# Attention scores of a graph stack as fp32 products of each head's own 32 rows, in place of three products with a block-diagonal K

## The diff under test

Q and K are no longer split: ScalarE copies them from PSUM as fp32 (`qs`, `ks`), and VectorE's subtractions for their low parts, the DMAs, the block-diagonal tile and its zeroing are gone. The scores of a graph are eight fp32 products, one for each head, of 32 rows by 128 columns with 128 columns moving. They come in two halves of four: a half takes two of the four row groups of the array, one writing into the first bank and one into the second, and the second half waits until the first has finished. The heads stand in PSUM in another order (`slot`). The row maxima of a graph now wait for both halves. VectorE's small memsets after some waits (`wait_apart`) are plain waits now, and the output of `mix` has a tile of its own. The order strings of TensorE, ScalarE, VectorE, GpSimd and SyncE are new; TensorE's is shown.

```diff
--- before.py
+++ after.py
 TENSOR_ORDER = """
-    g_u5.5+0 m_x3t+1 c_y.1+3 g_a.0+1 g_a.1+1 m_x2t.0+2 m_x2t.1+2 g_turn.4+0 g_turn.5+0 c_out0.0+3 m_k.0+2
-    m_k.1+2 g_hu.0+1 c_out0.1+3 m_v.0+2 m_v.1+2 g_hu.1+1 m_q.0+2 m_q.1+2 g_r.0+1 c_x1t.0+3 g_r.1+1 c_x1t.1+3
-    m_score.0+2 m_score.1+2 g_v.0+1 g_z.0+1 m_score.2+2 m_score.3+2 g_v.1+1 c_h.0+3 c_h.1+3 g_u5.0+1
-    m_turn.0+2 m_turn.1+2 g_u5.1+1 m_mix.0+2 g_z.1+1 g_turn.0+1 c_h.2+3 m_score.4+2 c_h.3+3 m_score.5+2
-    g_a.2+1 m_turn.2+2 g_turn.1+1 c_s2+3 g_hu.2+1 g_a.3+1 m_turn.3+2 g_hu.3+1 m_mix.1+2 g_r.2+1 g_r.3+1
-    m_score.6+2 m_score.7+2 g_z.2+1 m_turn.4+2 g_v.2+1 m_turn.5+2 g_v.3+1 c_et+3 g_u5.2+1 m_mix.2+2 c_hp.0+3
-    g_u5.3+1 g_z.3+1 m_turn.6+2 m_turn.7+2 g_turn.2+1 c_hp.1+3 m_mix.3+2 g_turn.3+1 g_a.4+1 g_a.5+1
-    m_proj.0+2 m_proj.1+2 g_hu.4+1 g_hu.5+1 c_y.0+4 g_r.4+1 g_r.5+1 g_v.5+1 g_v.4+1 g_z.4+1 g_z.5+1 g_u5.4+1
+    m_x3t+1 g_a.0+1 c_out0.0+3 m_x2t.0+2 m_x2t.1+2 g_turn.4+0 c_out0.1+3 g_a.1+1 g_turn.5+0 m_k.0+2 m_k.1+2
+    m_v.0+2 m_v.1+2 m_q.0+2 m_q.1+2 g_hu.0+1 m_score.0+2 g_hu.1+1 m_score.1+2 c_x1t.0+3 c_x1t.1+3 g_r.0+1
+    g_r.1+1 m_score.2+2 g_v.0+1 m_score.3+2 g_z.0+1 g_v.1+1 m_turn.0+2 c_h.0+3 g_u5.0+1 m_turn.1+2 c_h.1+3
+    g_u5.1+1 m_mix.0+2 g_z.1+1 c_h.2+3 m_score.4+2 g_turn.0+1 m_score.5+2 c_h.3+3 g_turn.1+1 g_a.2+1
+    g_hu.2+1 g_a.3+1 g_hu.3+1 c_s2+3 m_turn.2+2 m_turn.3+2 g_r.2+1 m_mix.1+2 g_r.3+1 m_score.6+2 g_v.2+1
+    m_score.7+2 g_v.3+1 g_z.2+1 m_turn.4+2 g_u5.2+1 m_turn.5+2 c_et+3 g_u5.3+1 m_mix.2+2 g_z.3+1 c_hp.0+3
+    m_turn.6+2 m_turn.7+2 g_turn.2+1 c_hp.1+3 m_mix.3+2 g_a.4+1 g_turn.3+1 m_proj.0+2 c_y.0+4 m_proj.1+2
+    g_a.5+1 g_hu.4+1 g_hu.5+1 g_r.4+1 g_r.5+1 g_v.4+1 g_v.5+1 c_y.1+4 g_z.4+1 g_u5.4+1 g_u5.5+1 g_z.5+1
 """
...
-        k_both = sb("k_both", [128, 2, KB, G, N], F32R)
-        khi, klo = k_both[:, 0, :, :, :], k_both[:, 1, :, :, :]
-        kd_both = sb("kd_both", [128, 2, KB, HB, 2, N], F32R)
-        kd_hi, kd_lo = kd_both[:, 0, :, :, :, :], kd_both[:, 1, :, :, :, :]
+        qs = sb("qs", [128, KB, G, N])
+        ks = sb("ks", [128, KB, G, N])
+        ohi, olo = pair("o", [128, KB, G, N])
...
+        def slot(k_, h_):
+
+
+            return h_ % 2 * HB + h_ // 2 * KB + k_
...
-            def spread_k(g, pair_):
-
-                if pair_ == 0:
-                    if later(g):
-                        sp.wait_ge(sc_mm, scores(g, 0))
-                    else:
-                        sp.wait_ge(k_zeros, 1)
-                    sp.wait_ge(k_lo, KB * g + KB)
-                else:
-                    sp.wait_ge(sc_mm, scores(g, 2 * KB))
-                own = slice(2 * pair_, 2 * pair_ + 2)
-                src = k_both[:, :, :, :, :].rearrange("p s k g n -> p (s k) g n").bitcast(F32)
-                dst = kd_both[:, :, :, :, :, :].rearrange("p s k h g n -> p (s k) h g n").bitcast(F32)
-                for h in range(HB):
-                    r = slice(h * HD, h * HD + HD)
-                    sp.dma_start(dst[r, :, h, :, :], src[r, :, own, :]).then_inc(k_spread, 16)
...
             def x2_hi_part(g, k_):
                 act.wait_ge(x2t_mm, KB * g + k_ + 1)
                 if later(g):
+                    act.wait_ge(q_mm, KB * g)
+                act.activation(fhi[:, k_, :, :], feat(MP)[:, k_, :, :], ACT.Copy).then_inc(x2_hi, 1)
+
+            def k_copy(g, k_):
+                act.wait_ge(k_mm, KB * g + k_ + 1)
+                if later(g):
                     act.wait_ge(sc_mm, scores(g, 0))
-                act.activation(fhi[:, k_, :, :], feat(MP)[:, k_, :, :], ACT.Copy).then_inc(x2_hi, 1)
-
-            def k_hi_part(g, k_):
-                act.wait_ge(k_mm, KB * g + k_ + 1)
-                if later(g):
-                    act.wait_ge(proj_mm, 2 * g)
-                act.activation(khi[:, k_, :, :], feat(MP)[:, k_, :, :], ACT.Copy).then_inc(k_hi, 1)
+                act.activation(ks[:, k_, :, :], feat(MP)[:, k_, :, :], ACT.Copy).then_inc(k_copied, 1)
...
-            def q_hi_part(g, k_):
-                act.wait_ge(q_mm, KB * g + KB)
-                act.activation(fhi[:, k_, :, :], feat(MP)[:, k_, :, :], ACT.Copy).then_inc(q_hi, 1)
+            def q_copy(g, k_):
+                act.wait_ge(q_mm, KB * g + k_ + 1)
+                if later(g):
+                    act.wait_ge(sc_mm, scores(g, 0))
+                act.activation(qs[:, k_, :, :], feat(MP)[:, k_, :, :], ACT.Copy).then_inc(q_copied, 1)
...
             def o_hi_part(g, b):
                 act.wait_ge(o_mm, G * g + b + 1)
-                if b == 0:
-                    act.wait_ge(k_spread, 16 * HB * (2 * g + 2))
-                act.activation(khi[:, :, b, :], MP[:, 0, 0:KB * N].rearrange("p (k n) -> p k n", k=KB),
+                if b == 0 and later(g):
+                    act.wait_ge(proj_mm, 2 * g)
+                act.activation(ohi[:, :, b, :], MP[:, 0, 0:KB * N].rearrange("p (k n) -> p k n", k=KB),
...
-            def wait_apart(signal, value, spot):
-
-
-                dve.wait_ge(signal, value)
-                dve.memset(unused[:, spot:spot + 1], 0.0)
...
-            def k_lo_part(g, k_):
-                dve.wait_ge(k_hi, KB * g + k_ + 1)
-                dve.tensor_tensor(klo[:, k_, :, :], feat(MP)[:, k_, :, :], khi[:, k_, :, :], ALU.subtract).then_inc(k_lo, 1)
-
-            def q_lo_part(g, k_):
-                dve.wait_ge(q_hi, KB * g + k_ + 1)
-                dve.tensor_tensor(flo[:, k_, :, :], feat(MP)[:, k_, :, :], fhi[:, k_, :, :], ALU.subtract).then_inc(q_lo, 1)
-
             def p_max(g, n):
                 b, k_ = divmod(n, KB)
                 if b >= 2 or later(g):
                     dve.wait_ge(pt_mm, scores(g, n - 2 * KB) + 1)
-                wait_apart(sc_mm, scores(g, n) + 1, 2)
+                dve.wait_ge(sc_mm, scores(g, KB * b + KB))
...
             def score(g, n):
-                b, k_ = divmod(n, KB)
-                if b == 0:
-                    pe.wait_ge(q_lo, KB * g + KB)
-                if b == 1:
-                    pe.wait_ge(sc_max, scores(g, n - KB) + 1)
-                if b % 2 == 0:
-                    pe.wait_ge(k_spread, 16 * HB * (2 * g + b // 2 + 1))
-                if b >= 2 and k_ == 0:
+                b, half = divmod(n, KB)
+                if n == 0:
+                    pe.wait_ge(k_copied, KB * g + KB)
+                    pe.wait_ge(q_copied, KB * g + KB)
+                if half == 1:
+
+                    pe.wait_ge(sc_mm, scores(g, n))
+                if half == 0 and b == 1:
+                    pe.wait_ge(sc_max, scores(g, KB))
+                if half == 0 and b >= 2:
                     pe.wait_ge(o_lo, G * g + b - 1)
-                if b >= 2 and k_ == 1:
-                    pe.wait_ge(pt_copied, scores(g, n - 2 * KB) + 1)
-                three(pe, MP[:, k_, :], (fhi[:, k_, b, :], flo[:, k_, b, :]),
-                      (kd_hi[:, k_, :, b % 2, :], kd_lo[:, k_, :, b % 2, :]), True, True).then_inc(sc_mm, 1)
+                    pe.wait_ge(pt_copied, scores(g, KB * b - KB))
+                for k_ in range(KB):
+                    for h_ in (2 * half, 2 * half + 1):
+                        r = slice(h_ * HD, h_ * HD + HD)
+                        last = pe.matmul(heads(MP)[:, slot(k_, h_), :], qs[r, k_, b, :], ks[r, k_, b, :],
+                                         start=True, stop=True)
+                last.then_inc(sc_mm, 1)
...
                         last = pe.matmul(MP[h_ * HD:h_ * HD + HD, 0, k_ * N:k_ * N + N],
-                                         vs[:, b, f:f + HD], PT[b % 2][:, k_ * HB + h_, :], start=True, stop=True)
+                                         vs[:, b, f:f + HD], PT[b % 2][:, slot(k_, h_), :], start=True, stop=True)
...
-                pair_of(MP, i, WP, khi, klo).then_inc(proj_mm, 1)
+                pair_of(MP, i, WP, ohi, olo).then_inc(proj_mm, 1)
```

More of the change, by code:

```diff
@@ L60 @@
-    c_norm1.1+3 g_vtanh.5+1 m_h0hi+2 m_ht+2 c_yhi.1+4 m_x2hi.0+3 m_x2hi.1+3
+    m_x2hi.0+2 m_x2hi.1+2 m_kcopy.0+2 g_ahi.0+1 m_kcopy.1+2 g_ahi.1+1 c_norm0.0+3 m_vcopy.0+2 m_vcopy.1+2
+    m_qcopy.0+2 m_qcopy.1+2 c_norm0.1+3 g_norm+0 g_rtanh.0+1 c_x1hi.0+3 c_x1hi.1+3 g_rtanh.1+1 g_rhi.0+1
+    m_exp.0+2 g_rhi.1+1 m_exp.1+2 m_exp.2+2 m_ptcopy.0+2 g_vtanh.0+1 m_ptcopy.1+2 c_hcopy.0+3 g_ztanh.0+1
+    g_vtanh.1+1 m_ohi.0+2 c_hcopy.1+3 g_ztanh.1+1 c_hcopy.2+3 g_hhi.0+1 g_hncopy.0+1 g_hhi.1+1 g_hncopy.1+1
@@ new lines @@
+    g_ahi.2+1 m_exp.3+2 c_hcopy.3+3 g_ahi.3+1 m_exp.4+2 m_ptcopy.2+2 m_ptcopy.3+2 g_rtanh.2+1 m_ohi.1+2
+    m_exp.5+2 g_rtanh.3+1 c_exp+3 g_rhi.2+1 g_rhi.3+1 m_exp.6+2 m_ptcopy.4+2 g_ztanh.2+1 g_vtanh.2+1
+    m_ptcopy.5+2 m_exp.7+2 c_etcopy+3 m_ohi.2+2 g_vtanh.3+1 g_hhi.2+1 g_ztanh.3+1 m_ptcopy.6+2 m_ptcopy.7+2
+    g_hncopy.2+1 c_eluexp.0+3 m_ohi.3+2 g_hhi.3+1 c_eluexp.1+3 g_hncopy.3+1 g_ahi.4+1 g_ahi.5+1 c_yhi.0+4
+    m_norm0.0+2 g_rtanh.4+1 m_norm0.1+2 g_rtanh.5+1 g_rhi.4+1 g_rhi.5+1 c_yhi.1+4 c_norm1.0+3 g_ztanh.4+1
@@ L61 @@
+    g_vtanh.4+1 g_vtanh.5+1 c_norm1.1+3 g_ztanh.5+1 m_h0hi+2 m_ht+2
 """
 VECTOR_ORDER = """
```

(64 more changed lines are left out.)

## The program it belongs to

```python
qkv = (x @ w_qkv).reshape(b, n, 3, H, hd).transpose(2, 0, 3, 1, 4)
q, k, v = (qkv[0], qkv[1], qkv[2])
attn = jnp.einsum('bhnd,bhmd->bhnm', q, k) * scale
attn = jnp.where(attn_mask[None, None] == 0, -jnp.inf, attn)
attn = jax.nn.softmax(attn, axis=-1)
o = jnp.einsum('bhnm,bhmd->bhnd', attn, v).transpose(0, 2, 1, 3).reshape(b, n, d)
o = o @ w_proj + b_proj
```

## Where the time went without the edit

| what | value |
|---|---|
| median of 3 runs | 1492.06 us (1490.11 to 1493.33) |
| the profiled execution's own time, and its span | 1489.78 us, 1487.9 us |
| TensorE (PE) busy | 1408.5 us, 95% of the span |
| VectorE (DVE) busy | 1103.0 us, 74% |
| ScalarE (ACT) busy | 984.1 us, 66% |
| GpSimd (POOL) busy | 552.6 us, 37% |
| mean granted TensorE clock | 0.982 of full speed |

### One profiled run, no edit

One profiled execution on the slowest core, in us unless ns is written; L12 is line 12 of the kernel. 1 busy time (PEld: TensorE's weight loads), 2 busy tenths in 40 slices (PEclk: granted clock), 3 DMA queues, 4 the chain that ended last, 5 costly groups with the idle time before them and its releaser, 6 DMA issues.

```text
span 1487.9 us, 26738 instructions
## 1 busy us (share of the span) xinstructions
PE 1408.5 (95%) x8768; PEld 1183.8 (80%) x8768; DVE 1103.0 (74%) x3633; ACT 984.1 (66%) x2620; POOL 552.6 (37%) x843
## 2 busy tenths in 40 slices
PE   4658999999999999999999999999999999999985
PEld 4547888888888888888888888888888888877864
DVE  4665787877778787777878777787877778786654
ACT  3464848667684866768486676848667684866643
POOL 2353253433425343342524334252434425342400
PEclk8798999999999999999999999999999999999998
DMA  5101011020101102010110201011020100101000
GB/s 152 29 15 33 11 29 30 1 58 1 48 11 29 30 1 58 1 49 10 29 29 1 58 1 49 10 30 30 1 57 2 49 10 15 30 1 43 1 15 15
DMA packets 41291, 39.86 MB, mean 27 GB/s; under 512 B 3777, under 2 KB 41153, under 8 KB 41153
## 3 DMA queue, kind: packets, MB, share of 16 engines
q1 hardware_dynamic: 41152, 38.16, 10.1%
HBM read 12.98 MB, written 8.39 MB: 14 GB/s over the span
## 4 chain that ended last, share of the span: by engine, by line
PE 68%; POOL 11%; DVE 10%; issue 6%; ACT 3%; DMA 0%; SPq 0%; POOLq 0%; ACTq 0%; DVEq 0%
PE GQ L254 7%; PE GQ L256 6%; PE GQ L255 6%; PE MP L254 5%; PE MP L256 5%; PE MP L255 5%; PE GP L254 4%; PE GP L255 4%; PE GP L256 4%; PE GP L932 4%; PE MP L1031 3%; PE CP L254 2%; PE MP L926 2%; POOL on L439 2%; PE CP L256 2%
## 5 line engine op out<-in xcount | busy, mean ns | idle before, releaser
L427 POOL TENSOR_TENSOR p<-p,prd 128x512 f32<-128x512 f32 x128 | 133.3, 1041 | 419.5 <-DVE prd L797 419.5
L532 ACT ACTIVATE p<-p,pnm 128x128 f32<-128x128 f32 x512 | 198.4, 391 | 27.5 <-DVE pnm L791 27.4
L254 PE MATMUL GQ<-a_lo,w_hi 128*128 128x512 f32 x384 | 157.4, 410 | 0.0
L256 PE MATMUL GQ<-a_hi,w_hi 128*128 128x512 f32 x384 | 151.9, 395 | 0.0
L255 PE MATMUL GQ<-a_hi,w_lo 128*128 128x512 f32 x384 | 151.5, 395 | 0.0
L848 DVE SCALAR_TENSOR_TENSOR rt<-rt,ht 128x512 f32<-128x512 f32 x96 | 64.6, 687 | 76.5 <-ACT rt L577 76.5
L787 DVE CUSTOM_DVE_ANT_0 p<-MP,mask 128x128 f32<-128x128 f32 x512 | 118.0, 285 | 1.1 <-issue 1.1
L434 POOL TENSOR_TENSOR x2b<-ob,x2b 128x512 f32<-128x512 f32 x32 | 41.4, 1293 | 168.9 <-DVE ob L809 168.9
L577 ACT ACTIVATE rt<-GQ,bias_r 128x512 f32<-128x512 f32 x96 | 65.3, 682 | 53.1 <-PE GQ L256 53.1
L594 ACT ACTIVATE hv<-GP,bias_v 128x512 f32<-128x512 f32 x96 | 66.0, 688 | 50.9 <-PE GP L256 50.8
L861 DVE TENSOR_TENSOR hv<-hv,ht 128x512 f32<-128x512 f32 x96 | 74.7, 779 | 32.0 <-ACT hv L594 32.0
(11 more groups left out here) (196 smaller groups left out, 4656.1 us busy)
## 6 DMA issues: line engine op xcount, KB each, us to landing
kd_both<-k_both SPq DMA_DIRECT2D x128, 128.0 KB, 2.6
xin<-in_x SPq DMA_DIRECT2D x16, 512.0 KB, 4.1
out<-hv SPq DMA_DIRECT2D x16, 512.0 KB, 2.9
p<-in_w SPq DMA_DIRECT2D x2, 256.0 KB, 4.6
p<-in_wqkv SPq DMA_DIRECT2D x2, 256.0 KB, 6.2
pt<-in_w SPq DMA_DIRECT2D x2, 256.0 KB, 3.5
hu<-in_w SPq DMA_DIRECT2D x2, 256.0 KB, 4.1
rt<-in_w SPq DMA_DIRECT2D x2, 256.0 KB, 4.7
```

The costliest lines, as they stand in the source:

```text
L254: pe.matmul(dst, lhs[0], rhs[1], start=start, stop=False, skip_group_check=shared)
L256: return pe.matmul(dst, lhs[0], rhs[0], start=False, stop=stop, skip_group_check=shared)
L427: pool.tensor_tensor(p, p, prd[b % 2][:, block_heads(k_)].unsqueeze(2).to_broadcast((128, HB, N)), ALU.mult).then_inc(sc_norm, 1)
L532: last = act.activation(p[:, h_, :], p[:, h_, :], ACT.Exp, bias=pnm[b % 2][:, h_:h_ + 1], scale=SCALE, accum_out=pden[b % 2][:, h_:h_ + 1])
```

## Measured

New time over old: 1.0063, so slower.

The changed kernel takes 1501.98 us (median of 4, 1499.26 to 1502.28) against 1492.37 us before in the same comparison: a ratio of 1.0063, 95% interval 1.0045 to 1.0080. It is slower by about 9.6 us, where 20 us were to be gained. The profiled execution has a span of 1500.2 us, 12.3 us more than before.

The account below looks back on a forecast made before the run. TensorE was taken to bound the kernel. Scores falling from 1.45 to 1.14 us a graph save 0.31 us for each of 64 graphs, 20 us, plus 2 us in the first group: 1470 us, from 1452 to 1493.

Parts of the forecast that it names:

- TensorE alone counts in the middle of the kernel: Between 500 and 600 us TensorE is busy 99.82 of 100 us, so work removed from other engines saves nothing there.
- Two row groups overlap like the column groups: In a half's score products, two row groups were assumed to run side by side: 8 x 0.112 / 2 us.
- The strongest way to the other side: Score products: row groups do not overlap, a graph takes 1.79 us, the kernel about 1514 us; slower in all had 0.16.
- Starting and changing over costs 0.12 us a half: On TensorE, each half adds 0.12 us to its overlapped products, taken from the product with V, making 0.57 us.
- The milder way: New orders or maxima awaiting both halves starve TensorE a fraction of a microsecond a graph, eating the gain; slower overall 0.16.
- The wait of the second half for the first: Between a graph's score halves, the wait should be hidden, since the new order puts other work between them.
- 2 us in the filling: At the pipeline's start, the first group's scores come a shorter way without their DMA, gaining 2 us.

## Looking back

### Why the prediction was wrong

The forecast was 1470 us, from 1452 to 1493, with 0.78 for faster; the kernel takes 1501.98 us and is slower by 0.63%. The main cause is the price of dividing TensorE's array into row groups and back, about 0.40 us where the forecast had 0.12 us. Each half of a graph's scores (four of its eight products) pays it, 128 times in all. An extra 32-row product put into the old kernel 128 times cost 0.41 us more each than the same product over all 128 rows (1567.34 against 1514.44 us).

- **TensorE alone counts in the middle of the kernel: right.** It is busy for 99.47 of 100 us after the change, and a group of four graphs takes 87.78 us in place of 86.78. What VectorE, the DMA queues and GpSimd were spared there bought nothing.
- **Two row groups overlap like the column groups: right.** The instructions start in pairs, and a further pair takes 0.11 us, as long as one full-height fp32 instruction. The strongest way to the other side that the forecast named, no overlap and about 1514 us, did not come about. The Trainium skill, "TensorE: Matmul & The Clock Gate", Part 3 (packing small matmuls), says that products on different row groups run concurrently, and this trace agrees.
- **Starting and changing over costs 0.12 us a half: wrong, and this is the step that failed.** The sum had 0.45 us of products and 0.12 us of change-over for a half, 1.14 us a graph. The products' 0.45 us was right; the half takes 0.85 us, so 0.40 us goes to the ends. Against the 0.23 us at which full-height products follow each other, the one ahead of the scores takes 0.32 us and the first one behind them 0.35 us, 0.21 us for both; the remaining 0.19 us (0.64 - 0.45) is inside, before the second pair and after the last. A graph costs 1.70 us, not 1.14 us; 64 graphs of 0.56 us are 36 us, and 1470 + 36 = 1506 us is close to what was measured; of the 4 us between them, the emptying of the pipeline, 3.1 us shorter, may be a part. The mistake was in the reading: the 0.12 us came from the product with V, sixteen instructions on four column groups in 0.57 us; that time covers its own instructions only. Its neighbours in the same trace carry the larger part of the price: the product ahead of it takes 0.33 us and the first one behind it 0.34 us, both in place of 0.23 us, so that the block costs 0.34 us over its 0.45 us. With that figure the forecast's own sum gives 0.45 + 0.34 = 0.79 us a half, 1.58 us a graph, 0.13 us more than before, and about 1498 us for the kernel with the forecast's 2 us off: no gain (an estimate, which takes row groups to change over at the price of column groups). The Trainium skill, "TensorEngine Tiling (Array Packing)", Key Properties, says that a change of the tiling mode drains the engine; the trace agrees: the weights of the first 32-row product start to load 0.32 us after the product ahead has started, where those of a full-height product in the same place start to load with it.
- **How the overlap was lost.** With all score products full-height, so without overlap and without change-over, a half takes 0.88 us against 0.85 us, and the kernel 1513.14 us (1.66% above before, against 0.63%; part of that lies in the filling of the pipeline). The overlap saves 0.45 us a half, and the change-over takes 0.40 us of it back. What is left cannot pay for using eight fp32 products, two instructions each, where six fp32r products took 1.45 us.
- **The milder way that the forecast named, new orders or maxima that starve TensorE: a small part.** TensorE's idle time in the middle rose from 0.18 to 0.53 us in 100 us, some 4 us over the 1100 us in the middle (an estimate), mostly in a new wait for the low part `r_lo` of the fourth layer (8.9 us in all, in place of 0.2 us). That is small against the 36 us of the change-overs, but not against the 9.6 us by which the kernel became slower. With the old orders the new scores took 1519.88 us, 1.95% more than before, since TensorE then waits for the third layer's norms and for the maxima. With the new orders the old scores took 1525.83 us, since TensorE then waits for the low parts of K and Q. Neither cross gives the orders' own share: code and orders fit each other. How much of the 9.6 us the best order would still take back stays open.
- **The wait of the second half for the first: hidden, as forecast.** It shows 4 times, with 1.0 us in all. With the halves side by side, where it shows, a graph's scores cost 1.63 us in place of 1.70 us, one change-over fewer for one exposed wait; the kernel took 1500.57 us, 0.79% above before, which can't be told from the changed kernel.
- **2 us in the filling: gained at first, then gone.** The first product with V starts 1.85 us earlier (77.04 in place of 78.89 us), although the mean granted clock of the first 100 us is lower, 0.74 in place of 0.86; that of the second group starts only 0.16 us earlier. The clock is no rival: from 200 to 1300 us it is 1.00 in both, and the difference arises there.

### What to carry to other kernels

Before a product is put on a part of TensorE's array, count the changes between divisions that the order brings, and price each by the distance between the full-height products on either side of such a block in a trace that has one, not by the block's own length: here 0.40 us a block, nearly as much as four full-height fp32 instructions of 0.11 us in a row. Overlap pays when a block is long against that; eight instructions in two row groups were too few, and other work put between a graph's two halves to hide a wait doubled the number of change-overs, though putting the halves together again gained only 0.15 of the 87.78 us of a group. And the order strings belong to the code they were made for: the old code under the new orders lost 2.5%, and the new code was 1.3% slower under the old orders than under the new ones, either way more than the change itself.

### What the runs showed of the hardware

The price of a change of division did not depend on how well the block used the array: 0.40 us around eight overlapped instructions, and around two that had nothing to overlap with (1567.34 - 1490.27) / 128 = 0.60 us less their own 0.22 us, that is 0.38 us. A full-height fp32 block among fp32r products has a price too, but a small one: the first fp32r product after it takes 0.32 us in place of 0.23 us, while the last fp32 instruction ahead of it gives way early (0.14 us for two instructions that take 0.112 us each in a stream), so that an extra full-height product cost (1514.44 - 1490.27) / 128 = 0.19 us in all, less than the 0.22 us of its two instructions.
